# Summing two slots per matmul in the last round of a graph kernel's blocks

## The chip, the cores and the metric

The kernel runs on one core of a Trainium2 chip. The metric is device time in microseconds of one execution, and the median of several runs counts. The engines are named as in the profile: PE (TensorE, with its weight loads as PEld), DVE (VectorE), ACT (ScalarE), POOL (GpSimd) and SP (SyncE, which issues plain DMAs).

## The reference

A graph of 6250 nodes with 256 features and 100000 edges goes through two layers of pre-norm graph attention (8 heads each, with a feed-forward part of 1024) and one layer with 64 edge types (4 heads). In all three, each node gathers the keys and values of its edges' source nodes, weights the values by a softmax over its edges, and sums them. That sum is what the change touches:

```python
scores = jnp.einsum('ehd,ehd->eh', q[dst], k[src]) * scale
m = jax.ops.segment_max(scores, dst, num_segments=n)
ex = jnp.exp(scores - m[dst])
z = jax.ops.segment_sum(ex, dst, num_segments=n)
attn = ex / z[dst]
agg = jax.ops.segment_sum(attn[:, :, None] * v[src], dst, num_segments=n)
```

After it the sum is projected (`agg @ wo`), added to the node's row, normalized and, in layers 0 and 1, sent through `gelu(xn2 @ w1 + b1) @ w2`.

## The kernel before

A first stage counts and sorts: nodes are ranked by their number of edges and cut into 49 blocks of 128 nodes, one node on each partition. A layer then goes over the 49 blocks. A node's edges stand in slots; slot i of a block is one indirect DMA of POOL, which fetches for each of the 128 nodes the key and value row (2 x 256 floats) of its i-th edge's source (`gather_round`, L1260). Four slots are a chunk (`CH`), six chunks a round (`CPS`). Most blocks have a single round of three to six chunks; blocks with more than 24 edges at a node have earlier rounds, each complete, and then a last round. The slots lie in `kv`, which holds two rounds: round k + 2 may be gathered into a chunk when PE has summed that chunk of round k (`used`) and DVE has taken the chunk of round k + 1 (`taken`).

All five engines run the same loop over blocks, each with its own program order, and are tied by semaphores. The order within an iteration is written out by hand (`iteration` in each engine's part, `typed_iteration` for ACT in layer 2). In iteration b:

- DVE multiplies keys by the query, chunk by chunk (L1324; in layer 2 it adds the relation rows first, L1316), reduces to heads (L1329), takes maxima, then does `second(b-2)` (L1497), which waits for the feed-forward result (`f2`), the residual and statistics of b-1, the sum of weights, and last `weigh` (L1429), which multiplies the values of each chunk by their weights.
- PE does the first half of the feed-forward of b-2 (L1950, 32 records), turns the sums of b-1 (`turn_sums`, two transposes of `agg` on L477), does the second half (`feed_out`, L1963), the output projection of b-1 (`project_sums`), the next layer's k, v and q for b-3 (L489), turns the normalized rows (`turn_hidden`, `turn_normed`), and last runs `sums(b)`. In layer 2 there is no feed-forward, and the relation rows of the next round (`relation_rows`, L1887 to L1904) stand between.
- ACT takes the sums of b-1 out of PSUM (`take_sums`, L1643, into `agg`), loads the table and does Gelu (`hidden`, L1715), then copies the turned sums (L1647), does the exp of b, normalizations (L1720), copies to the records (L1750), and waits for the sums of b. In layer 2, copy, turned sums and the matching of types follow one another.
- POOL does a scatter of finished rows (L1224), a gather of node rows (L1240, layers 0 and 1), and then the block's gathers.

`sums` (L1866 to L1879) adds on PE by an identity matrix: a first matmul (L1869, `start=True`) brings the running sum `acc_scaled` into `ps_acc`, one matmul for each slot adds 256 columns to the same 256 columns (L1875), and a closing one of 32 columns (L1878) adds zeros and reports `summed`. `ps_acc` has 512 columns, of which 256 are in use. An f32 matmul is two records in the trace. For an earlier round `sum_out` (L1625) copies the sum back; for the last round `take_sums` does.

Of the kernel before, what the change touches and what calls it, by code (L numbers as in the profile page):

```python
# [14 lines left out]
P = 128  # L15
N = 6250
E = 100000
D = 256
# [3 lines left out]
KD = D // P  # L22
# [4 lines left out]
CH = 4  # L27
# [24 lines left out]
SCATTER_LAG = 5  # L52
STORE_LAG = 6
LIGHT = 9


def settle(eng):
# [46 lines left out]
def build(nc, x, src, dst, edge_type_64, w, out):  # L104

    with ExitStack() as ctx:
        def sb(name, shape, dt=F32):
            return ctx.enter_context(nc.sbuf_tensor(name, shape, dt))

        def pb(name, shape, dt=F32):  # L110
            return ctx.enter_context(nc.psum_tensor(name, shape, dt))
# [34 lines left out]
        ident = sb("ident", [P, P])  # L146
# [47 lines left out]
        acc = sb("acc", [P, D])  # L194
        zold = sb("zold", [P, 8])
        acc_scaled = sb("acc_scaled", [P, D])
        agg = sb("agg", [P, D])
        deg_rank = sb("deg_rank", [P, NB])[:]
        window_later = sb("window_later", [P, 2 * W], I32)
        window_at_later = sb("window_at_later", [P, 1], I32)  # L200
# [5 lines left out]
        aggT = sb("aggT", [P, KD, P])  # L206
# [14 lines left out]
        ps_t = ps_t_out[:, 0:D].rearrange("p (c n) -> p c n", c=KD)  # L221
# [4 lines left out]
        ps_acc = pb("ps_acc", [P, 512])  # L226
# [247 lines left out]
        def transposes(to, of, done):  # L474

            for c in range(KD):
                mm = nc.tensor.transpose(to[:, c, :], of[:, c * P:(c + 1) * P], ident[:])  # L477
            mm.then_inc(done, 1)
# [21 lines left out]
        with nc.Block() as block:  # L500
# [151 lines left out]
            def _(dve):  # L652
# [86 lines left out]
                def ranks():  # L739
# [3 lines left out]
                    step(nc.vector.tensor_scalar(total, total, 12582912.0, None, ALU.subtract))  # L743
                    step(nc.vector.tensor_scalar(total_in, total, -2.0, float(NB - 1 - LIGHT), ALU.mult, ALU.add))
                    step(nc.vector.scalar_tensor_tensor(out=total, in0=total, scalar=float(NB - LIGHT), in1=total_in,
                                                        op0=ALU.is_ge, op1=ALU.mult))
# [332 lines left out]
        for l in range(3):  # L1079
# [6 lines left out]
            s = dict(between, **{name: sem(f"l{l}_{name}") for name in moved_by_dma})  # L1086
# [39 lines left out]
            with nc.Block() as block:  # L1126
# [495 lines left out]
                def _(act):  # L1622
# [17 lines left out]

                    def take_sums(rounds):
                        act.wait_ge(s["summed"], rounds)
                        nc.scalar.copy(agg[:], ps_acc[:, 0:D]).then_inc(s["agg"], 1)  # L1643

                    def turn_sums(b):
                        act.wait_ge(s["aggT"], b + 1)
# [216 lines left out]

                @block.tensor
                def _(pe):
                    def sums(k, chunk0, filled):  # L1866

                        pe.wait_ge(s["scaled"], k + 1)
                        nc.tensor.matmul(ps_acc[:, 0:D], ident[:], acc_scaled[:], start=True, stop=False,  # L1869
                                         skip_group_check=True)  # L1870
                        with pe.Fori(0, filled) as c:
                            pe.wait_ge(s["weighted"], chunk0 + c + 1)
                            at = chunks[:, one((k % 2) * CPS + c), :, D:2 * D]
                            for slot in range(CH):
                                mm = nc.tensor.matmul(ps_acc[:, 0:D], ident[:], at[:, :, slot, :].rearrange(  # L1875
                                    "p a d -> p (a d)"), start=False, stop=False, skip_group_check=True)
                            mm.then_inc(s["used"], 1)
                        nc.tensor.matmul(ps_acc[:, 0:32], ident_b[:], zeros_b[:, 0:32], start=False, stop=True,  # L1878
                                         skip_group_check=True).then_inc(s["summed"], 1)  # L1879
# [25 lines left out]

                    def turn_sums(b):
                        pe.wait_ge(s["agg"], b + 1)
                        transposes(ps_t, agg, s["aggT"])

                    def project_sums(b):  # L1910
                        if typed:
# [71 lines left out]
                    def iteration(b):  # L1983
# [15 lines left out]
                        if exists(b):  # L1999
                            counts = blocks.next(b)  # L2000
                            k, chunk0, filled = last_round(counts)
# [12 lines left out]
                        if exists(b - 2) and not typed:  # L2014
                            turn_normed(b - 2)
                        if exists(b):
                            sums(k, chunk0, filled)

                    pe.sem_inc(s["used"], 2 * CPS)
                    blocks = Blocks(pe)  # L2020
# [42 lines left out]
```

## Time and profile before

| what | value |
|---|---|
| median of 3 runs | 4565.42 us (4559.7 to 4568.7) |
| span of the profiled execution | 6464.2 us |
| PE busy, share of the span | 3974.3 us, 61% |
| PEld | 2909.4 us, 45% |
| DVE | 3512.3 us, 54% |
| ACT | 1921.7 us, 30% |
| POOL | 2945.1 us, 46% |
| DMA of the gathers' queue, share of 16 engines | 40.6% |

The profiled execution has no time of its own beside its span, and its span is longer than any timed run; both numbers are used below, each under its name. Busy shares are means over the counting stage and three layers. In a row of the timeline, the bracket gives the engine's idle time before the instruction and what ended it; "issue" is a wait for nothing that the profile shows. PE's ends are modelled, so distances between starts are the safer reading.

### The profile page before, as it was taken

The numbers are of one execution on the slowest core, as the hardware profiler recorded it, in microseconds if no ns is written. First come the engines' busy times: TensorE is split into PE (matmuls) and PEld (weight loads), VectorE is DVE, ScalarE is ACT, GpSimd is POOL, SyncE is SP. The second block draws the span as 40 slices with busy tenths as digits, with TensorE's granted clock in tenths as the row PEclk, the third lists the DMA queues.
The fourth block names the chain that finished last, engine by engine and source line by source line (L and its number), as shares of the span: only waits on it lengthen the run. The fifth ranks groups of instructions, "written<-read, shape, count | busy, mean of one in ns | idle before, by whom it ended". The sixth has DMA issues, their size and how long they took to land. (4 is left out here: it accounts for less than half of the span.)

```text
span 6464.2 us, 95809 instructions
## 1 busy us (share of the span) xinstructions
PE 3974.3 (61%) x17667; PEld 2909.4 (45%) x17668; DVE 3512.3 (54%) x5215; ACT 1921.7 (30%) x4404; POOL 2945.1 (46%) x2969
## 2 busy tenths in 40 slices
PE   8555455666666666565566666666666456666556
PEld 6222343454554444444444444444444345444444
DVE  6431445554554455345555555444446577777666
ACT  3332222222222232332222222222234233333333
POOL 0230445544544444334555444444424466666554
PEclk9777777777777777777777777777787677877777
DMA  3343545555554445444555555444434456665554
GB/s 123 129 116 80 156 133 159 155 156 155 159 161 137 137 143 147 126 128 141 165 161 163 155 147 145 140 140 140 140 107 134 137 163 174 179 173 158 158 148 121
DMA packets 384173, 935.62 MB, mean 145 GB/s; under 512 B 143750, under 2 KB 156256, under 8 KB 384106
## 3 DMA queue, kind: packets, MB, share of 16 engines
q0 software_dynamic: 232080, 751.31, 40.6%
q1 hardware_dynamic: 151708, 182.79, 8.6%
q10 hardware_dynamic: 320, 0.84, 0.0%
q8 instruction: 18, 0.29, 0.0%
q14 instruction: 47, 0.38, 0.0%
HBM read 791.63 MB, written 143.30 MB: 145 GB/s over the span
## 5 line engine op out<-in xcount | busy, mean ns | idle before, releaser
L1260 POOL DMA_INDIRECT kv<-kv_dram,idx x2616 | 2592.1, 991 | 1475.8 <-issue 765.0
L1875 PE MATMUL ps_acc<-kv,ident 128*128 x5232 | 1268.4, 403 | 66.7 <-issue 59.2
L1875 PEld LDWEIGHTS ps_acc<-kv,ident 128*128 128x128 f32 x5232 | 1057.0, 204 | 272.9 <-issue 116.6
L1329 DVE TENSOR_REDUCE sc<-kv 128x32 f32 (+2 forms) x654 | 791.8, 1214 | 366.6 <-issue 351.7
L1950 PE MATMUL ps_big<-xnaT,w_ffn 128*128 128x128 f32 x3136 | 529.5, 302 | 649.2 <-issue 645.4
L1324 DVE TENSOR_TENSOR kv<-kv,ps_q 128x1024 f32 x654 | 786.3, 1215 | 230.3 <-issue 227.3
L1963 PE MATMUL ps_w<-w_ffn,shared 128*128 128x256 f32 x1568 | 558.9, 532 | 396.0 <-ACT shared L1715 336.5
L1429 DVE TENSOR_TENSOR kv<-kv,ps_q x654 | 754.8, 1216 | 49.7 <-issue 40.2
L1950 PEld LDWEIGHTS ps_big<-xnaT,w_ffn 128*128 128x128 f32 x3136 | 450.6, 210 | 699.3 <-issue 687.7
L1963 PEld LDWEIGHTS ps_w<-w_ffn,shared 128*128 128x128 f32 x1568 | 426.0, 279 | 541.3 <-ACT shared L1715 388.1
L1643 ACT COPY agg<-ps_acc 128x256 f32<-128x256 f32 x147 | 54.7, 372 | 1994.6 <-remote 1080.8
L1224 POOL DMA_INDIRECT kv_dram<-rec_out,scatter_to x98 | 100.3, 1024 | 832.2 <-issue 832.2
L1715 ACT ACTIVATE shared<-ps_big,b 128x128 f32<-128x128 f32 x784 | 213.8, 381 | 524.1 <-remote 519.5
L477 PE MATMUL ps_t<-ident,xna 128*128 128x128 f32 x392 | 96.2, 332 | 393.9 <-ACT xna L1720 190.3
L489 PE MATMUL ps_kv<-w_qkv,xnbT 128*128 128x512 f32 x588 | 333.2, 695 | 0.0
L1316 DVE TENSOR_TENSOR kv<-kv,w_ffn x218 | 265.9, 1220 | 43.5 <-issue 30.7
L1240 POOL DMA_INDIRECT rec_in<-in_x,node_at x49 | 49.9, 1019 | 472.0 <-issue 472.0
L1497 DVE TENSOR_TENSOR rec_out<-h,ps_w 128x256 f32 (+1 forms) x49 | 20.6, 421 | 448.8 <-PE ps_w L1963 395.4
L477 PEld LDWEIGHTS ps_t<-ident,xna 128*128 128x128 f32 x392 | 47.1, 157 | 457.1 <-ACT xna L1720 234.5
L1499 DVE TENSOR_TENSOR h<-h,ps_w 128x256 f32<-128x256 f32 x49 | 20.6, 421 | 417.9 <-PE ps_w L1963 388.2
L456 ACT ACT_TABLE_LOAD x96 | 123.2, 1283 | 362.8 <-DVE mv L1520 362.7
L477 PE MATMUL ps_t<-ident,agg 128*128 128x128 f32 x294 | 84.7, 361 | 220.3 <-issue 176.4
(235 smaller groups left out, 5188.7 us busy)
## 6 DMA issues: line engine op xcount, KB each, us to landing
rec_dram<-rec_out SPq DMA_DIRECT2D x98, 512.0 KB
rec_in<-rec_dram SPq DMA_DIRECT2D x98, 512.0 KB
kv<-kv_dram,idx POOLq DMA_INDIRECT x2616
rec_by_node<-rec_in SPq DMA_DIRECT2D x49, 512.0 KB
windows<-kv SPq DMA_DIRECT2D x49, 384.0 KB
kv_dram<-rec_in SPq DMA_DIRECT2D x49, 256.0 KB
rec_out<-in_x SPq DMA_DIRECT2D x48, 128.0 KB
w_ffn<-in_L_gnn_w SPq DMA_DIRECT2D x4, 1024.0 KB
```

What stands on the lines that cost most here:

```text
L456: nc.scalar.activation(sd[:], mv[:, :, 1], ACT.Sqrt, bias=eps_col[:]).then_inc(done, 1)
L477: mm = nc.tensor.transpose(to[:, c, :], of[:, c * P:(c + 1) * P], ident[:])
L489: mm = nc.tensor.matmul(to, ofT[:, c, :], wt[:, c, a:z], start=False, stop=(c == KD - 1))
L1260: pool.indirect_dma_start(kv[:, u * W + slot, :], None, kv_dram[l], bass.IndirectOffsetOnAxis(ap=idx[:, u, slot:slot + 1], axis=0)).then_i ...
L1316: nc.vector.tensor_tensor(at, at, rel_of(k, c).unsqueeze(2).broadcast_to([P, CH, H, DH]), ALU.add).then_inc(s["relk"], 1)
L1324: nc.vector.tensor_tensor(at, at, q, ALU.mult).then_inc(s["mul"], 1)
L1329: nc.vector.tensor_reduce(scw[:, slice(c * CH * H, (c + 1) * CH * H) if isinstance(c, int) else bass.ds(c * (CH * H), CH * H)].rearrange(" ...
L1429: nc.vector.tensor_tensor(at, at, wt.unsqueeze(3).broadcast_to([P, CH, H, DH]), ALU.mult).then_inc(s["weighted"], 1)
L1715: nc.scalar.activation(gT[:, f, :], ps_big[:, f // 4, (f % 4) * P:(f % 4 + 1) * P], ACT.Gelu, bias=b_1[:, l, f:f + 1]).then_inc(s["g"], 1)
L1875: mm = nc.tensor.matmul(ps_acc[:, 0:D], ident[:], at[:, :, slot, :].rearrange("p a d -> p (a d)"), start=False, stop=False, skip_group_che ...
L1950: mm = nc.tensor.matmul(to, w_1[:, c, f * P:(f + 1) * P], xnaT[:, c, :], start=(c == 0), stop=(c == KD - 1))
L1963: mm = nc.tensor.matmul(to, gT[:, f, :], w_2[:, f, :], start=False, stop=(f == KF - 1))
```

## The change

For the last round of a block, `sums` gets `slots = SIDE = 2`: each matmul reads two neighbouring slots and writes 512 columns of `ps_acc`, even slots to the left half, odd ones to the right. A chunk has two such matmuls in place of four. Earlier rounds keep one slot per matmul. The first matmul still writes the left half only, with `start=True`, and the closing one is unchanged. `take_sums` copies 512 columns into an `agg` that is twice as wide. `turn_sums` turns four pieces of 128 columns in place of two, and the two pieces that belong together go to the same place in PSUM, the second added to the first; that is where the halves are added.

In the instruction lists DVE, POOL and SP are the same before and after but for line numbers; ACT's differs in the width of that copy; PE's in the matmuls of the last rounds, the address calculation ahead of each, and the turn.

```diff
--- before.py
+++ after.py
@@ -52,6 +52,7 @@
 SCATTER_LAG = 5
 STORE_LAG = 6
 LIGHT = 9
+SIDE = 2
 
 
 def settle(eng):
@@ -194,7 +195,7 @@
         acc = sb("acc", [P, D])
         zold = sb("zold", [P, 8])
         acc_scaled = sb("acc_scaled", [P, D])
-        agg = sb("agg", [P, D])
+        agg = sb("agg", [P, SIDE * D])
         deg_rank = sb("deg_rank", [P, NB])[:]
         window_later = sb("window_later", [P, 2 * W], I32)
         window_at_later = sb("window_at_later", [P, 1], I32)
@@ -1640,7 +1641,7 @@
 
                     def take_sums(rounds):
                         act.wait_ge(s["summed"], rounds)
-                        nc.scalar.copy(agg[:], ps_acc[:, 0:D]).then_inc(s["agg"], 1)
+                        nc.scalar.copy(agg[:], ps_acc[:, 0:SIDE * D]).then_inc(s["agg"], 1)
 
                     def turn_sums(b):
                         act.wait_ge(s["aggT"], b + 1)
@@ -1863,7 +1864,7 @@
 
                 @block.tensor
                 def _(pe):
-                    def sums(k, chunk0, filled):
+                    def sums(k, chunk0, filled, slots=1):
 
                         pe.wait_ge(s["scaled"], k + 1)
                         nc.tensor.matmul(ps_acc[:, 0:D], ident[:], acc_scaled[:], start=True, stop=False,
@@ -1871,9 +1872,11 @@
                         with pe.Fori(0, filled) as c:
                             pe.wait_ge(s["weighted"], chunk0 + c + 1)
                             at = chunks[:, one((k % 2) * CPS + c), :, D:2 * D]
-                            for slot in range(CH):
-                                mm = nc.tensor.matmul(ps_acc[:, 0:D], ident[:], at[:, :, slot, :].rearrange(
-                                    "p a d -> p (a d)"), start=False, stop=False, skip_group_check=True)
+                            for slot in range(0, CH, slots):
+                                mm = nc.tensor.matmul(
+                                    ps_acc[:, 0:slots * D].rearrange("p (s d) -> p s d", s=slots), ident[:],
+                                    at[:, :, slot:slot + slots, :].rearrange("p a s d -> p (a s) d"),
+                                    start=False, stop=False, skip_group_check=True)
                             mm.then_inc(s["used"], 1)
                         nc.tensor.matmul(ps_acc[:, 0:32], ident_b[:], zeros_b[:, 0:32], start=False, stop=True,
                                          skip_group_check=True).then_inc(s["summed"], 1)
@@ -1905,7 +1908,12 @@
 
                     def turn_sums(b):
                         pe.wait_ge(s["agg"], b + 1)
-                        transposes(ps_t, agg, s["aggT"])
+                        for c in range(KD):
+                            for side in range(SIDE):
+                                at = side * D + c * P
+                                mm = nc.tensor.matmul(ps_t[:, c, :], agg[:, at:at + P], ident[:], is_transpose=True,
+                                                      start=(side == 0), stop=(side == SIDE - 1))
+                        mm.then_inc(s["aggT"], 1)
 
                     def project_sums(b):
                         if typed:
@@ -2014,7 +2022,7 @@
                         if exists(b - 2) and not typed:
                             turn_normed(b - 2)
                         if exists(b):
-                            sums(k, chunk0, filled)
+                            sums(k, chunk0, filled, SIDE)
 
                     pe.sem_inc(s["used"], 2 * CPS)
                     blocks = Blocks(pe)
```

## Rows read from the trace of the kernel before

**Rows 1.** Spans: us from first to last instruction, mean granted clock of TensorE.
```profile
core 0: 6464.2 us, clock 0.764
```

**Rows 2.** Timeline, a pause in layer 0: start, us, instruction, idle before, releaser.
```profile
2507.96 0.37 PE L1950 MATMUL ps_big<-xnaT,w_ffn 128*128 128x128 f32 x1 [1.75 <-issue]
...
2514.03 0.37 ACT L1643 COPY agg<-ps_acc 128x256 f32<-128x256 f32 x1 [18.50 <-issue]
```

**Rows 3.** Timeline, a block of layer 0 without pause and without gathers.
```profile
2618.55 0.18 PE L1878 MATMUL ps_acc<-zeros_b,ident_b 128*128 128x32 bf16 x1
...
2618.57 3.82 PE L1950 MATMUL ps_big<-xnaT,w_ffn 128*128 128x128 f32 x32
...
2619.68 0.37 ACT L1643 COPY agg<-ps_acc 128x256 f32<-128x256 f32 x1 [6.69 <-PE ps_acc L1878]
...
2621.37 2.20 ACT L1715 ACTIVATE shared<-ps_big,b 128x128 f32<-128x128 f32 x8
...
2622.23 0.38 PE L477 MATMUL ps_t<-ident,agg 128*128 128x128 f32 x2
...
2622.75 3.72 PE L1963 MATMUL ps_w<-w_ffn,shared 128*128 128x256 f32 x16
...
2626.69 0.42 DVE L1497 TENSOR_TENSOR rec_out<-h,ps_w 128x256 f32 x1 [0.49 <-PE ps_w L1963]
...
2628.53 0.19 PEld L489 LDWEIGHTS ps_kv<-w_qkv,xnbT 128*128 128x128 f32 x1 [0.24 <-issue]
...
2628.95 0.19 PEld L489 LDWEIGHTS ps_kv<-w_qkv,xnbT 128*128 128x128 f32 x1 [0.24 <-issue]
...
2632.01 0.44 PE L477 MATMUL ps_t<-ident,xna 128*128 128x128 f32 x2 [0.77 <-ACT xna L1720]
...
2633.22 7.14 PE L1875 MATMUL ps_acc<-kv,ident 128*128 x32
...
2640.19 0.18 PE L1878 MATMUL ps_acc<-zeros_b,ident_b 128*128 128x32 bf16 x1
```

**Rows 4.** Busy us of engines in a stretch, instructions, clock, DMA share, GB/s.
```profile
2618.70:2640.40 21.70, 20.87 (x108) 15.99 (x107) 15.42 (x25) 11.07 (x25) 1.00 (x1) 1.00 0.09 37
```

**Rows 5.** Timeline of PE: the sums of two other blocks of layer 0.
```profile
804.80 5.42 PE L1875 MATMUL ps_acc<-kv,ident 128*128 x24
...
1867.08 8.87 PE L1875 MATMUL ps_acc<-kv,ident 128*128 x40
```

**Rows 6.** Timeline of POOL from one block's scatter into its gathers, layer 0.
```profile
2534.20 1.03 POOL L1224 DMA_INDIRECT kv_dram<-rec_out,scatter_to  x1 [11.68 <-issue]
...
2535.66 0.96 POOL L1260 DMA_INDIRECT kv<-kv_dram,idx  x1 [0.43 <-issue]
...
2536.93 0.95 POOL L1260 DMA_INDIRECT kv<-kv_dram,idx  x1 [0.31 <-issue]
```

**Rows 7.** Groups: count, busy us, mean ns of one, idle before, releasers.
```profile
L1260 POOL DMA_INDIRECT kv<-kv_dram,idx x2616 | 2592.1, 991 | 1475.8 <-issue 765.0 <-PE ps_acc L1875 340.4 <-DVEq L1303 140.6
L1875 PE MATMUL ps_acc<-kv,ident 128*128 x5232 | 1268.4, 403 | 66.7 <-issue 59.2 <-DVE kv L1429 7.5
...
L1324 DVE TENSOR_TENSOR kv<-kv,ps_q 128x1024 f32 x654 | 786.3, 1215 | 230.3 <-issue 227.3 <-DMA kv<-kv_dram,idx 0.9 <-DVE kv L1316 0.2
...
L477 PE MATMUL ps_t<-ident,agg 128*128 128x128 f32 x294 | 84.7, 361 | 220.3 <-issue 176.4 <-ACT agg L1643 43.5
...
L1643 ACT COPY agg<-ps_acc 128x256 f32<-128x256 f32 x147 | 54.7, 372 | 1994.6 <-remote 1080.8 <-issue 745.8 <-PE ps_acc L1878 168.1
...
L1750 ACT COPY rec_out<-ps_kv 128x512 f32 x90 | 51.4, 571 | 0.0
```

**Rows 8.** The line that takes the sums: count, ns min/median/max, first and last start.
```profile
L1643 ACT COPY agg<-ps_acc x147: 353/372/375, 688.6 to 6442.0; 128x256 f32<-128x256 f32 x147
```

**Rows 9.** Timeline of layer 2: two waits, for DVE and for the normalized rows.
```profile
5566.94 0.38 ACT L1652 COPY ps_q<-rec_in 128x256 f32 x1 [2.83 <-DVE sm L1384]
...
5570.21 0.69 PE L477 MATMUL ps_t<-ident,xna 128*128 128x128 f32 x2 [4.23 <-issue]
```

## The prediction

> **What bounds the kernel now.** I first set the profiled span beside the median. The span is 6464.2 us [rows 1], the median of the three timed runs 4565.42, so the profiled execution took 1.42 times as long, and its stretches have to be sorted before anything is priced from them. The timeline shows where the surplus sits: in most blocks there is a stretch in which PE, with all data at hand, starts one instruction every one to two microseconds (1.75 us idle ahead of one matmul of L1950), and ACT takes `agg` 18.5 us after its last instruction with nothing named to wait for [rows 2]. No rule of the program makes such a pause, and PE and ACT have it alike. I count it as belonging to the profiled execution, and price everything from stretches without it.
>
> One block of layer 0 has no such pause and no gather in flight, with the clock granted in full [rows 3, 4]. There the cycle, from one block's closing matmul of the sums (L1878) to the next, is 2640.19 - 2618.55 = 21.64 us, and PE is busy 20.87 of 21.70. Read along PE: sums end, the first feed-forward half follows at once, the two transposes of `agg` at 2622.23 without a wait, the second half at 2622.75 without a wait. Now DVE: it waits 0.49 us for that second half (L1497). Then PE waits 0.77 us for the normalized rows, and the sums run 7.14 us. So with 16 gathers in a block (32 records on L1875) this chain runs through PE, and what lengthens PE ahead of the second half lengthens the cycle.
>
> Other blocks differ. I call n the number of gathers of a block; before, 2n records stand on L1875. Counting the records between closing matmuls gives for layers 0 and 1 each 9 blocks of n = 12, 18 of n = 16, 15 of n = 20, 5 of n = 24 and 2 with two rounds; a 24 (n = 12) and a 40 (n = 20) stand in [rows 5].
> POOL issues each gather 1.25 to 1.27 us after the one before [rows 6]; I read distances of starts, since the busy 0.991 us [rows 7] leaves out what lies between them. A layer has 2616 / 3 = 872 gathers [rows 7], and each block of layers 0 and 1 has two more indirect transfers of about 1.46 us [rows 6]. POOL's step is thus 16 x 1.25 + 2.92 = 22.9 us at n = 16, 17.9 at 12 and 27.9 at 20.
> DVE pays three instructions of 1.215 us (L1324, and L1329 and L1429 likewise) for each further chunk of four gathers [rows 7], 3.65 us, where PE pays eight records of 0.2156, 1.72 us (0.2156 is (8.87 - 5.42) / 16 [rows 5]). So at n = 20 DVE comes after PE by 3.65 - 1.72 - 0.49 = 1.4 us, at 24.8 us. The longest is therefore POOL at n = 16, 20 and 24, and PE only at n = 12, where its chain is 21.64 - 1.72 = 19.9 us.
> A check on POOL: 2 x (1090 + 49 x 2.92) + (1090 + 49 x 1.46) = 3628 us, and with 689 us before the first `agg` [rows 8] 4317 of 4565. Little is left for anything else, which speaks for the 1.25 us in the timed runs too.
>
> **The sums.** Each last round's n slots go from 2n narrow records to n wide ones, with as many columns in all. Narrow ones start 0.2156 us apart, so two take 0.431. No wide record of this line exists yet; the nearest are the 512-column records of L489, whose weight loads start 0.42 us apart (2628.53, 2628.95) [rows 3]. The gain is between 0 and 0.011 us for each slot, at n = 16 between 0 and 0.18 us; I take 0, since the column count is the same and the row is rounded to a hundredth. The halved weight loads give nothing by themselves: they already run under the matmuls. The address calculations that fall away belong to PE's sequencer, which runs ahead of the matmuls. A chunk's buffer is freed after its last slot, as before.
>
> **The turn.** PE gets two more transposes with their weight loads. They have 128 columns, and records of that width start 0.11 us apart (L1950: 32 in 3.82 us, the last one's tail of some 0.3 included [rows 3]), so two cost 0.22. The other bound is the mean over all pairs, pauses and slower clock included: 84.7 / 147 = 0.58 us [rows 7]. I take 0.22, from the undisturbed stretch. The Trainium skill (TensorE: Matmul & The Clock Gate, Part 4: PE-mode transpose) measured about 275 ns for a transpose in a kernel, which speaks against this change: two would be 0.55 us and the sum near 12 us in place of 5. The trace has the pair done in 0.38 us (L477 at 2622.23) [rows 3], so the row decides.
>
> **The copy.** ACT's `agg` copy goes from 256 to 512 columns: 372 to 571 ns [rows 7], 0.20 us more. In layers 0 and 1 the table load and the Gelu steps queue behind it. They start at 2621.37 while PE begins to consume at 2622.75 [rows 3], so 0.20 us is hidden by 1.1 us of room. `agg` itself is ready at 2620.05, PE wants it at 2622.23: hidden too. If that cover went, it would cost 0.20 us a block.
> In layer 2 PE has no feed-forward: sums, copy, turn, `aggT` copy and projection follow each other, so copy and turn add 0.42 us there. Behind them ACT's queue holds the type matching and the exp, PE's the relation rows. In the block shown ACT then waits 2.83 us for DVE before it goes on with L1652, and PE 4.23 us for the next sums' start [rows 9]: 0.42 goes into these waits, and DVE, which ends them, never sees it. DVE, POOL and SP get and lose no instruction.
>
> **The sum.** What remains: 2 x 9 blocks of n = 12 at 0.22 is 4.0 us; the last two cycles of layers 0 and 1, with no gathers left, 4 x 0.22 = 0.9; the tail of layer 2, 0.4. Together 5.3 us. Added to the profiled span it would be 6469.5; added to the median, 4571 us, 0.12% more. The terms come from stretches without pauses, so they carry over to the timed runs unscaled. The span of the next profile won't show them: about 6% of the instructions vanish (half of the 5232 records of L1875, as many weight loads, and address calculations, of 95809), and if the pauses go by recorded instructions, some 100 us of 1900 go with them.
>
> **Rivals.** (a) *Slower: POOL's step is shorter in the timed runs than in the profile.* At (21.64 - 2.92) / 16 = 1.17 us per gather the n = 16 blocks turn from POOL to PE. Then 36 more blocks pay 0.22 us, 7.9 us more, 4579; if the transposes also cost 0.58, all 58 pay it: 4599. The blocks of n = 20 stay out, DVE being 1.4 us later. For it: POOL's 0.3 us between gathers has no named cause. Against it: the check above. (b) *Slower: layer 2's longer chain after the sums is not hidden.* 49 x 0.42 = 20.6 us, 4586. It decides where ACT's wait for DVE falls under 0.42 us, which is nearest in light blocks, where DVE has least to do. (c) *Faster: the narrow records cost more than their columns.* Their mean is 1268.4 / 5232 = 0.242 us [rows 7], 0.027 over the steady distance. If that excess hangs on each record, half of them saves 32 x 0.027 / 2 = 0.43 us at n = 16, more than the turn's 0.22; with POOL as under (a), 58 blocks gain 0.21, 12 us: 4553. Against it: the excess is pauses and slower clock, and steady rows have none. (d) *Faster: a wide record takes about two thirds of two narrow ones.* The sums of 5.2 to 6.9 us (12 and 16 slots) would lose some 2 us, in the 22 blocks and cycles of the sum 44 us: 4526. Against it: 512 columns take 0.42 and 256 take 0.216, the plain ratio. The Trainium skill (TensorE: Matmul & The Clock Gate, Back-to-back issue gap) gives such a rule for streams of loads and matmuls, 131 ns at 512 columns and 81 at 128. By that rule wider is much cheaper per column; the rows named don't show it.
>
> **How the numbers follow.** A measurement of this kernel tells about 0.2%, 9 us, from no change. My forecast, everything but light blocks hidden, has 0.62, nearly all of it within 0.2%. Rival (a) has 0.18 and (b) 0.08, both slower. Rival (c) has 0.06 and (d) 0.02, both faster. The last 0.04 I split between the sides. So faster 0.10, same 0.60, slower 0.30. The range goes from (c) at 4553 to a little over (b), 4590; it leaves out the 4599 and the 4526.
>
> **What would show it.** Records of the sums with 512 columns 0.42 to 0.43 us apart, half as many; the turn as four records, 0.22 us longer, with the second feed-forward half starting 0.2 us later after the sums' end in the gather-free block, whose cycle becomes about 21.9 us; `agg` copies of 0.57 us; in layer 2 the waits of ACT and PE for DVE shorter by up to 0.42 us and DVE's own distance between blocks unchanged. I am wrong if DVE or POOL in the steady blocks move with PE's 0.2 us, or if wide records start closer than 0.42.

## The result and the profile after

The changed kernel takes 4571.22 us, the median of 20 runs (4566.58 to 4576.76). The kernel before took 4565.26 us in 20 runs beside them (4559.70 to 4571.48). The ratio is 1.0014, 95% interval 1.0008 to 1.0020, so the change costs about 6 us, between 3.7 and 9.1. It is slower by less than the 0.2% that the prediction called "same". One run of all those below, 4672.6 us in the kernel with the turn alone at a granted clock of 0.78, was slow and is left out of its ratio, though not of its median.

The profiled execution of the changed kernel has none of the pauses of [rows 1, 2], and neither has a second profile of the kernel before, taken later. Their spans, the changed kernel first:

```profile
core 0: 4572.6 us, clock 0.872
```
```profile
core 0: 4557.8 us, clock 0.871
```

The 6464.2 us of [rows 1] were therefore a matter of that one execution. From here on the kernel before is read in its undisturbed profile. The span in front of the blocks differs by some microseconds from execution to execution, and so do groups of blocks: a later profile of the changed kernel has 4555.8 us, less than the kernel before. So the spans themselves don't tell 6 us apart; single blocks do.

The timeline of the changed kernel in the block of layer 0 that has no gathers in flight, the counterpart of [rows 3]; columns are start, duration, instruction, and in brackets the idle time before it:

```profile
1817.69 0.18 PE L1881 MATMUL ps_acc<-zeros_b,ident_b 128*128 128x32 bf16 x1
...
1817.72 3.82 PE L1958 MATMUL ps_big<-xnaT,w_ffn 128*128 128x128 f32 x32
...
1818.84 0.59 ACT L1644 COPY agg<-ps_acc 128x512 f32<-128x512 f32 x1 [8.31 <-PE ps_acc L1881]
...
1820.74 2.17 ACT L1716 ACTIVATE shared<-ps_big,b 128x128 f32<-128x128 f32 x8
...
1821.37 0.60 PE L1914 MATMUL ps_t<-ident,agg 128*128 128x128 f32 x4
...
1822.11 3.72 PE L1971 MATMUL ps_w<-w_ffn,shared 128*128 128x256 f32 x16
...
1832.58 7.10 PE L1876 MATMUL ps_acc<-kv,ident 128*128 x16
1833.08 0.19 PEld L1876 LDWEIGHTS ps_acc<-kv,ident 128*128 128x128 f32 x1 [0.24 <-issue]
...
1833.51 0.19 PEld L1876 LDWEIGHTS ps_acc<-kv,ident 128*128 128x128 f32 x1 [0.24 <-issue]
...
1839.51 0.18 PE L1881 MATMUL ps_acc<-zeros_b,ident_b 128*128 128x32 bf16 x1
```

The turn is four records in 0.60 us; it was two in 0.38. The second feed-forward half starts 1822.11 - 1817.69 = 4.42 us after the sums' end, before 2622.75 - 2618.55 = 4.20 [rows 3]. The wide records start 0.43 us apart, as their weight loads show, and the sums take 7.10 us in place of 7.14. The cycle is 1839.51 - 1817.69 = 21.82 us, before 21.64. The Gelu steps (L1716) still begin well ahead of L1971, the longer `agg` copy in front of them notwithstanding. The row of busy times of this stretch, counterpart of [rows 4]:

```profile
1817.70:1839.52 21.82, 21.00 (x93) 13.12 (x92) 13.95 (x24) 11.23 (x25) 1.00 (x1) 1.00 0.09 36
```

PE is busy 21.00 us of it, at full clock, with 93 records in place of 108.

The groups of the changed kernel (count, busy us, mean ns of one, idle time before them and what ended it), counterparts of [rows 7]:

```profile
L1261 POOL DMA_INDIRECT kv<-kv_dram,idx x2616 | 2593.1, 991 | 884.3 <-issue 738.4 <-PE ps_acc L1876 65.1 <-DVEq L1358 36.0
L1876 PE MATMUL ps_acc<-kv,ident 128*128 x2760 | 1307.7, 633 | 12.6 <-DVE kv L1430 9.7 <-issue 2.8
...
L1914 PE MATMUL ps_t<-ident,agg 128*128 128x128 f32 x588 | 91.8, 279 | 38.2 <-ACT agg L1644 38.2
L1644 ACT COPY agg<-ps_acc 128x512 f32<-128x512 f32 x147 | 86.0, 585 | 1079.8 <-PE ps_acc L1881 725.2 <-issue 354.5
```

And the same groups of the kernel before in its undisturbed profile:

```profile
L1260 POOL DMA_INDIRECT kv<-kv_dram,idx x2616 | 2588.8, 990 | 881.7 <-issue 744.2 <-PE ps_acc L1875 59.8 <-DVEq L1357 34.4
L1875 PE MATMUL ps_acc<-kv,ident 128*128 x5232 | 1308.8, 414 | 12.0 <-DVE kv L1429 9.7 <-issue 2.2
...
L477 PE MATMUL ps_t<-ident,agg 128*128 128x128 f32 x294 | 59.1, 283 | 27.3 <-ACT agg L1643 27.3
L1643 ACT COPY agg<-ps_acc 128x256 f32<-128x256 f32 x147 | 54.8, 373 | 1081.9 <-PE ps_acc L1878 723.1 <-issue 358.7
```

Four readings. Half as many records of the sums keep PE busy for 1307.7 us, where twice as many took 1308.8: the columns are paid, not the records. The turn costs 91.8 - 59.1 = 32.7 us more in 147 blocks, 0.22 each. The copy costs 585 - 373 = 212 ns more, and PE waits for it 38.2 - 27.3 = 10.9 us longer; 10.4 of these fall into layer 2, 0.21 us for each of its 49 blocks, as much as the copy grows. And POOL, at its gathers, waits for PE only 60 to 65 us in all: nearly all its time there is gathers and the 0.26 us between them.

### The profile page after: what moved, and what is told of

It reads as the page before. It is cut to its first block and busy times, and to the rows that moved or that the text cites. A ratio compares the mean times of both kernels' runs of the same rounds, so it can differ in the third digit from the quotient of the medians.

```text
span 4572.6 us, 90217 instructions
## 1 busy us (share of the span) xinstructions
PE 3617.6 (79%) x15489; PEld 2211.9 (48%) x15490; DVE 3491.8 (76%) x5215; ACT 1952.6 (43%) x4404; POOL 2960.9 (65%) x2969
## 5 line engine op out<-in xcount | busy, mean ns | idle before, releaser
L1876 PE MATMUL ps_acc<-kv,ident 128*128 x2760 | 1307.7, 633 | 12.6 <-DVE kv L1430 9.7
L1876 PEld LDWEIGHTS ps_acc<-kv,ident 128*128 128x128 f32 x2760 | 591.7, 217 | 669.6 <-issue 650.3
L1644 ACT COPY agg<-ps_acc 128x512 f32<-128x512 f32 x147 | 86.0, 585 | 1079.8 <-PE ps_acc L1881 725.2
L1958 PE MATMUL ps_big<-xnaT,w_ffn 128*128 128x128 f32 x3136 | 374.1, 278 | 2.8 <-ACT xnaT L1709 2.8
L1958 PEld LDWEIGHTS ps_big<-xnaT,w_ffn 128*128 128x128 f32 x3136 | 357.9, 192 | 35.1 <-issue 35.1
L1971 PE MATMUL ps_w<-w_ffn,shared 128*128 128x256 f32 x1568 | 364.6, 386 | 0.1
L1971 PEld LDWEIGHTS ps_w<-w_ffn,shared 128*128 128x128 f32 x1568 | 289.8, 190 | 47.5 <-ACT shared L1716 0.5
L1870 PE MATMUL ps_acc<-acc_scaled,ident 128*128 128x256 f32 x306 | 134.6, 535 | 121.4 <-DVE acc_scaled L1394 121.4
L1716 ACT ACTIVATE shared<-ps_big,b 128x128 f32<-128x128 f32 x784 | 213.9, 381 | 3.1 <-PE ps_big L1958 1.9
L633 POOL DMA_INDIRECT node_table<-kv x49 | 47.1, 961 | 250.0 <-DVE kv L753 235.3
L490 PEld LDWEIGHTS ps_kv<-w_qkv,xnbT 128*128 128x128 f32 x588 | 112.5, 213 | 123.1 <-issue 123.1
```

The lines of the kernel that those rows point to most:

```text
L490: mm = nc.tensor.matmul(to, ofT[:, c, :], wt[:, c, a:z], start=False, stop=(c == KD - 1))
L1716: nc.scalar.activation(gT[:, f, :], ps_big[:, f // 4, (f % 4) * P:(f % 4 + 1) * P], ACT.Gelu, bias=b_1[:, l, f:f + 1]).then_inc(s["g"], 1)
L1876: mm = nc.tensor.matmul(ps_acc[:, 0:slots * D].rearrange("p (s d) -> p s d", s=slots), ident[:], at[:, :, slot:slot + slots, :].rearrange( ...
L1958: mm = nc.tensor.matmul(to, w_1[:, c, f * P:(f + 1) * P], xnaT[:, c, :], start=(c == 0), stop=(c == KD - 1))
L1971: mm = nc.tensor.matmul(to, gT[:, f, :], w_2[:, f, :], start=False, stop=(f == KF - 1))
```

## Experiments

Where times follow a ratio, it is that to the kernel before on the same chip, in 21 to 27 runs beside. Differences in us are the interval's ends times some 4560.

A table that most of this section uses: the cycle, which is the distance from one start of the sums' closing matmul to the next, in us, grouped by layer and by n, the number of gathers of the round that is summed. It is worked out from all 153 closing matmuls of one profiled execution of each kernel; where two numbers stand, they are two executions (of the kernel before, its two undisturbed ones). Medians for n = 12 show the usual block; means show what a group of blocks adds to the time.

| blocks | before | changed | six turns | POOL longer | six turns, layer 2 |
|---|---|---|---|---|---|
| layer 0, 8 of n = 12, median | 20.00, 19.96 | 20.17, 20.14 | 21.03 | 19.95 | 19.96 |
| layer 1, 8 of n = 12, median | 20.46, 20.44 | 20.61, 20.61 | 21.50 | 20.45 | 20.43 |
| layer 0, 18 of n = 16, median | 21.77, 21.71 | 21.91, 21.94 | 22.91 | 21.74 | 21.69 |
| layer 0, 18 of n = 16, mean | 22.54, 22.60 | 22.73, 22.55 | 22.90 | 23.00 | 22.60 |
| layer 1, 18 of n = 16, median | 22.18, 22.17 | 22.33, 22.32 | 23.27 | 22.18 | 22.18 |
| layer 1, 18 of n = 16, mean | 22.64, 22.74 | 22.66, 22.77 | 23.45 | 23.12 | 22.66 |
| layer 0, 15 of n = 20, mean | 27.61, 27.61 | 27.60, 27.48 | 27.64 | 28.09 | 27.65 |
| layer 2, 8 of n = 12, mean | 19.25, 19.21 | 19.84, 19.81 | 20.40 | 19.71 | 20.31 |
| layer 2, 18 of n = 16, mean | 23.12, 23.21 | 23.12, 23.12 | 23.23 | 23.21 | 23.21 |

**The kernel before once more (e1_before_again).** No edit.

> The kernel before, unchanged, for a second trace of it. Both theories: no difference in time. If the pauses of the first trace belong to that execution alone, the span is now near 4563 us and no stretch has PE waiting 1 to 2 us for nothing named. Forecast's theory (POOL bounds blocks of 16, 20 and 24 gathers in layers 0 and 1, PE those of 12): blocks of 16 run longer than the gather-free block's 21.64 us, near POOL's 22.9. Rival a (PE bounds blocks of 16 too): they run at 21.6 to 21.7 us.

Measured: 4559.64 us in the one run, span 4557.8. It gave the undisturbed trace above. Its blocks of n = 16 decide nothing by themselves: in layer 0 their median is 21.77 us, near rival (a)'s 21.6 to 21.7, and their mean 22.54, nearer POOL's 22.9.

**The turn alone.** The sums stay narrow, and each piece is turned twice, the second turn overwriting the first:

```diff
-                        transposes(ps_t, agg, s["aggT"])
+                        for c in range(KD):
+                            for _ in range(2):
+                                mm = nc.tensor.transpose(ps_t[:, c, :], agg[:, c * P:(c + 1) * P], ident[:])
+                        mm.then_inc(s["aggT"], 1)
```

> The kernel before with each of the two pieces of the sums turned twice to the same place: the two added transposes alone, sums and copy as before. Forecast's theory: +5 us over the kernel before (22 cycles at 0.22), 4570. Rival a: blocks of 16 pay as well, 58 cycles at 0.22, +13 us. Rival b (layer 2's chain): up to +11 more.

Measured: 4563.23 us, ratio 1.0012 [1.0003, 1.0022], +1.4 to +10 us. Its turn is again four records in 0.60 us, and the gather-free cycle of layer 0 is 1830.74 - 1808.87 = 21.87 us, 0.23 over the kernel before. Rival (a)'s +13 lies outside.

**The copy alone.** The left half is copied twice, so ACT writes 512 columns; turned as before:

```diff
-        agg = sb("agg", [P, D])
+        agg = sb("agg", [P, 2 * D])
...
-                        nc.scalar.copy(agg[:], ps_acc[:, 0:D]).then_inc(s["agg"], 1)
+                        nc.scalar.copy(agg[:].rearrange("p (s d) -> p s d", s=2),
+                                       ps_acc[:, 0:D].unsqueeze(1).broadcast_to([P, 2, D])).then_inc(s["agg"], 1)
```

> The kernel before with ACT's copy of the sums 512 columns wide (the left half written twice), sums and turn as before: the 0.20 us of the copy alone. Forecast's theory: 0 to +0.5 us over the kernel before. Rival b (layer 2's chain not hidden): 49 blocks at 0.20, +10 us.

Measured: 4556.23 us, ratio 0.9998 [0.9989, 1.0008], -5 to +4 us. The copy takes 586 ns, and in layers 0 and 1 the median cycles of n = 12 and n = 16 stay within 0.05 us (gather-free 21.64). The copy is hidden there. Rival (b)'s +10 for layer 2 lies outside.

**The wide sums alone.** Summed as in the changed kernel, but only the left half is copied and turned, so the odd slots' share is left out of the output (against the kernel before; `sums` itself is as in the changed kernel):

```diff
-                        nc.scalar.copy(agg[:], ps_acc[:, 0:D]).then_inc(s["agg"], 1)
+                        nc.scalar.copy(agg[:, 0:D], ps_acc[:, 0:D]).then_inc(s["agg"], 1)
...
-                            sums(k, chunk0, filled)
+                            sums(k, chunk0, filled, SIDE)
```

> Only the wide sums: copy and turn as before, so the odd slots' half is left out of the result and never added. Forecast's theory: 0, at most -2 us (22 cycles at up to 0.18 us would be -3). Rival c (the records' excess halves): 58 blocks at 0.43 us, -25 us. Rival d (a wide record two thirds of two narrow ones): -44 us or more.

Measured: 4555.28 us, ratio 0.9994 [0.9985, 1.0003], -7 to +1 us. The gather-free cycle is 1831.49 - 1809.89 = 21.60, against 21.64, and the blocks of n = 12 of layer 0 have a median of 19.94. So the wide records give back some 0.04 us a block. The -25 us of rival (c) and the -44 of rival (d) lie outside.

**The change in layers 0 and 1 only, and in layer 2 only.** The number of slots that are added side by side is chosen by layer (the second kernel has the condition the other way round), and copy and turn follow it (against the changed kernel):

```diff
+            side_of = SIDE if not typed else 1
...
-                            sums(k, chunk0, filled, SIDE)
+                            sums(k, chunk0, filled, side_of)
```

> The whole change in layers 0 and 1; layer 2 as in the kernel before (narrow records, one copy of 256 columns, two transposes). My theory: the time lost lies in the PE-bound blocks of layers 0 and 1, 18 blocks of n = 12 and four last cycles, so this kernel loses nearly all that the changed kernel loses, 4 to 6 us over the kernel before. Rival (b), the longer chain of layer 2 is what costs: it would lose about nothing here (0 to 1 us). Since the wide records alone gave some 0.04 us a block back, an amount nearer 4 than 6 fits my theory too.

> The whole change in layer 2 only; layers 0 and 1 as in the kernel before. My theory: copy and turn go into waits for DVE that are there anyway, so between 0 and +0.5 us. Rival (b), 49 blocks pay 0.42 us: +20 us; if only the light blocks pay, some +5. The cycles of layer 2 come in steps of about 2 us, so a single execution may be off by one or two such steps either way without that meaning anything; the median over the rounds decides.

Measured: layers 0 and 1 only 4557.01 us, ratio 1.0005 [0.9996, 1.0014], -2 to +6 us; layer 2 only 4558.73, ratio 1.0003 [0.9994, 1.0012], -3 to +5 us. Rival (b), 20 us in layer 2, is excluded. How the 6 us divide between the two is not told by these times: each alone is within its uncertainty of nothing. The cycles tell it, below.

**Six turns.** The turn alone again, with `range(6)` in place of `range(2)`: ten transposes more than before in every block.

> The kernel before with each piece of the sums turned six times over in place of once: ten more transposes, 10 x 0.11 = 1.1 us more on PE in each block, nothing else changed (each turn overwrites the one before, so the result is the same). It asks how many blocks follow PE. My theory: PE bounds the 18 blocks of n = 12 and the four last cycles, 22 x 1.1 = 24 us in layers 0 and 1; the blocks of n = 16 have POOL's step of 22.9 us against PE's then 22.7, so they just hide it; layer 2 hides it in its waits for DVE. Rival (a), PE bounds n = 16 too: 58 x 1.1 = 64 us. If layer 2's chain is not hidden either, up to 49 x 1.1 = 54 us more on each of these.

Measured: 4602.59 us, ratio 1.0093 [1.0078, 1.0109], +36 to +50 us. That is neither the 24 of my theory nor the 64 of rival (a). By the table, the 16 blocks of n = 12 in layers 0 and 1 grow by 1.03 to 1.06 each, 17 us, as expected. The blocks of n = 20 stand still. Those of n = 16, which I had expected to hide it, grow too, in the mean by 0.36 us in layer 0 and 0.81 in layer 1: 18 x 0.36 + 18 x 0.81 = 21 us. The eight blocks of n = 12 in layer 2, put at nothing, grow by 1.15 to 1.19 each, 9 us. Together this is 47 us, inside the interval. How n = 16 grows, the starts of closing matmuls in layer 0 show. First the kernel before:

```profile
1583.11 0.18 PE L1878 MATMUL ps_acc<-zeros_b,ident_b 128*128 128x32 bf16 x1
...
1604.75 0.18 PE L1878 MATMUL ps_acc<-zeros_b,ident_b 128*128 128x32 bf16 x1
...
1626.85 0.18 PE L1878 MATMUL ps_acc<-zeros_b,ident_b 128*128 128x32 bf16 x1
...
1651.47 0.18 PE L1878 MATMUL ps_acc<-zeros_b,ident_b 128*128 128x32 bf16 x1
```

Then the kernel with six turns:

```profile
1590.30 0.18 PE L1878 MATMUL ps_acc<-zeros_b,ident_b 128*128 128x32 bf16 x1
...
1613.20 0.18 PE L1878 MATMUL ps_acc<-zeros_b,ident_b 128*128 128x32 bf16 x1
...
1636.16 0.18 PE L1878 MATMUL ps_acc<-zeros_b,ident_b 128*128 128x32 bf16 x1
...
1659.07 0.18 PE L1878 MATMUL ps_acc<-zeros_b,ident_b 128*128 128x32 bf16 x1
```

Before, the distances are 21.64, 22.10 and 24.62: PE's own cycle, and now and then a longer one. DVE's wait for gathered rows in the first and in the third of them (total us, times, longest):

```profile
DVE kv L1324 <- DMA kv<-kv_dram,idx: 0.5, 1, 0.5
...
DVE kv L1324 <- DMA kv<-kv_dram,idx: 2.4, 1, 2.4
```

PE in its turn waits 0.8 and 2.6 us for the normalized rows; the other 1.2 us of the third are a granted clock of 0.93 in place of 1.00, at which PE is busy 22.07 us in place of 20.82. The mean of the 18 is 22.54. With six turns the distances are 22.90, 22.96, 22.91: PE's chain, now longer than 22.54, sets every block. So a mean of about 22.55 us belongs to POOL, and PE has 22.55 - 21.65 = 0.9 us of room in layer 0. In layer 1 PE's own cycle is 22.18 and the mean 22.64, room 0.46 (0.56 by the other execution).

**POOL longer.** The kernel before with one more instruction of POOL ahead of the gathers of each round, on a spare tile, and a wait for its end behind them:

```diff
+        spare = sb("spare", [P, 2 * D], I32)
...
+                            nc.gpsimd.iota(spare[:], pattern=[[1, 2 * D]], base=0, channel_multiplier=0).then_inc(s["spare"], 1)
                             pick(pool, k % 2, lambda u: gather_round(u, k, chunks_left))
                             pool.nop()
+                            spared.wait()
+                            settle(pool)
```

> The kernel before with one more instruction on POOL ahead of each round's gathers: numbers written over 512 columns of a spare tile that nobody reads. From rows of the kernel before (229 ns for 128 columns, 118 for one) it takes about 0.56 us, with a hand-over as between gathers up to 0.85; I take 0.6. It asks how many rounds follow POOL. My theory: POOL bounds the rounds of n = 16, 20, 24 and the rounds of the blocks that have two, 40 and more in each of layers 0 and 1, so these two layers grow by some 80 x 0.6 = 48 us, and the blocks of n = 12 don't grow (POOL has 2 us of room there). Layer 2 has 51 rounds, and adds between 0 and 31 us. So +48 to +79 in all. Rival (a), PE bounds n = 16: layers 0 and 1 grow by 44 x 0.6 = 26 us only.

Measured: 4598.01 us, ratio 1.0082 [1.0062, 1.0101], +28 to +46 us. The group of the added instruction:

```profile
L1290 POOL IOTA spare<- 128x512 int32 x153 | 88.5, 578 | 27.9 <-DMA idx<-slot_index 26.4
```

The blocks of n = 20 grow by 0.48 us in layer 0 and 0.43 in layer 1, so that is what it comes to on the path, less than its 0.58 us of busy time. The blocks of n = 16 grow by about as much in the mean (0.46 and 0.48, by the other execution 0.40 and 0.38), although their medians stay; in layers 0 and 1 the blocks of n = 12 don't grow. With the trace of six turns this settles rival (a): in n = 16 POOL sets the pace in the mean, PE only the single block. My 48 us for layers 0 and 1 took 0.6 for the 0.48, and counted rounds that hardly follow: n = 16 and n = 20 add some 29 us in the two layers, the five blocks of n = 24 only 1 to 3 us a layer, and the blocks with two rounds nothing to be seen.

**Six turns in layer 2 only.** As six turns, with `range(6 if typed else 1)`.

> The kernel before with each piece of the sums turned six times over in layer 2 only: ten more transposes in each block there, about 1.1 us on PE (each turn overwrites the one before). It asks which blocks of layer 2 have a chain from sums to turn to relation rows on the path. As predicted, all of layer 2 hides the longer chain: 0 us. Rival (b), no block hides it: 49 x 1.1 = 54 us. A middle theory formed from the run with six turns everywhere, whose light blocks of layer 2 (n = 12, eight of them) grew by 9 us together while those of n = 16, 20 and 24 stood still: the light blocks alone pay, 8 to 10 us, plus 1.1 in the tail.

**Both kernels once more on that chip.** No edits.

> The changed kernel once more, on the same chip as the other two. My theory, from the runs so far: +2.6 us in the 16 blocks of n = 12 of layers 0 and 1 (0.16 each), some 0.6 where no gathers are left, 0.4 in the tail, and, by the middle theory, 0.4 in each of the eight light blocks of layer 2, 3.4 together: 4 (without them) to 7 us over the kernel before. The blocks of n = 16 keep their mean of 22.5 to 22.7 us, their shortest cycles 0.15 to 0.2 us longer.

> The kernel before once more, for a second undisturbed trace of it beside the other two: the light blocks of layer 2 at a mean of 19.2 to 19.5 us with shortest cycles of 17.9 us, if the 18.3 us of the changed kernel there comes from the change.

Measured: six turns in layer 2 4570.31 us, ratio 1.0015 [1.0006, 1.0024], +3 to +11 us; the changed kernel 4568.56, ratio 1.0014 [1.0005, 1.0023], +2 to +10 us; the kernel before 4561.99 in its one run, its median in all runs there 4562.06. With ten more transposes in every block of layer 2 the eight blocks of n = 12 grow by 1.06 to 1.10 us, the 18 of n = 16 by nothing to be seen. That is what the middle theory gave: the light blocks of layer 2 pay, the other 40 or so don't. But they don't pay evenly: with six turns all but the first take 20.4 to 20.5 us, where short cycles of 17.9 and longer ones stood before.

The same light blocks in the kernel before (third profile), again starts of closing matmuls:

```profile
3294.58 0.18 PE L1878 MATMUL ps_acc<-zeros_b,ident_b 128*128 128x32 bf16 x1
...
3314.53 0.18 PE L1878 MATMUL ps_acc<-zeros_b,ident_b 128*128 128x32 bf16 x1
...
3332.43 0.18 PE L1878 MATMUL ps_acc<-zeros_b,ident_b 128*128 128x32 bf16 x1
```

And in the changed kernel on the same chip:

```profile
3294.70 0.18 PE L1881 MATMUL ps_acc<-zeros_b,ident_b 128*128 128x32 bf16 x1
...
3313.00 0.18 PE L1881 MATMUL ps_acc<-zeros_b,ident_b 128*128 128x32 bf16 x1
...
3334.92 0.18 PE L1881 MATMUL ps_acc<-zeros_b,ident_b 128*128 128x32 bf16 x1
```

The short cycle was 3332.43 - 3314.53 = 17.90 us and is now 3313.00 - 3294.70 = 18.30. The four profiles in which layer 2 is copied and turned as before and POOL does nothing more have a shortest cycle of 17.87 to 17.90 there, the turn alone and the copy alone 18.11 each, the whole change 18.30. Longer cycles, up to 22 us, stand between the short ones in all of them; the mean of the eight is 19.21 to 19.45 in those four profiles, 19.77 to 19.84 in the three with the whole change. What releases the long ones was not tried; POOL's added instruction moves that mean as well (19.71), so it hangs not on the chain of PE and ACT alone.

Inside such a short cycle, the kernel before, ACT and DVE:

```profile
3321.80 1.15 ACT L1676 ACTIVATE shared<-shared 128x512 bf16<-128x512 bf16 x2
3322.08 0.26 DVE L1384 TENSOR_TENSOR sm<-sm,mrun 128x100 f32<-128x100 f32 x1
...
3323.14 0.27 ACT L1659 ACTIVATE ps_q<-sm 128x100 f32<-128x100 f32 x1
...
3323.44 0.26 DVE L1389 TENSOR_REDUCE zrun<-ps_q 128x4 f32<-128x100 f32 x1 [0.42 <-ACT ps_q L1659]
```

And the changed kernel:

```profile
3302.02 0.26 DVE L1385 TENSOR_TENSOR sm<-sm,mrun 128x100 f32<-128x100 f32 x1
...
3302.40 1.15 ACT L1677 ACTIVATE shared<-shared 128x512 bf16<-128x512 bf16 x2
...
3303.74 0.27 ACT L1660 ACTIVATE ps_q<-sm 128x100 f32<-128x100 f32 x1
...
3304.04 0.26 DVE L1390 TENSOR_REDUCE zrun<-ps_q 128x4 f32<-128x100 f32 x1 [1.09 <-ACT ps_q L1660]
```

ACT's last exp of the type matching (L1676, now L1677) ends after DVE's `sm` in both. ACT goes on without a wait, and it is DVE that waits for ACT's exp of the scores (L1659, now L1660): 0.42 us before, 1.09 now. From the sums' closing matmul that exp starts 3323.14 - 3314.53 = 8.61 us later before, 3303.74 - 3294.70 = 9.04 now: 0.43 more, the copy's and the turn's 0.42, and the next sums come as much later.

A long cycle of the same blocks goes otherwise. In those that begin at 3332.43 and at 3313.00 (20.28 and 21.92 us long) ACT does wait for `sm`, with a copy that stands ahead of the exp; first the kernel before, then the changed one:

```profile
3342.20 0.38 ACT L1652 COPY ps_q<-rec_in 128x256 f32 x1 [1.36 <-DVE sm L1384]
...
3322.81 0.38 ACT L1653 COPY ps_q<-rec_in 128x256 f32 x1 [0.96 <-DVE sm L1385]
```

That is 9.77 and 9.81 us after the closing matmul: the wait is 0.40 us shorter, and the exp comes no later. So in a short cycle the 0.42 is paid, and in such a long one it goes into the wait. What DVE waits for that exp in all eight blocks together (total us, times, longest), in the kernel before, the changed one, and with six turns in layer 2:

```profile
DVE zrun L1389 <- ACT ps_q L1659: 2.7, 7, 0.5
...
DVE zrun L1390 <- ACT ps_q L1660: 5.9, 7, 1.9
...
DVE zrun L1389 <- ACT ps_q L1659: 10.6, 8, 1.8
```

The four profiles without the longer chain have 2.7 to 3.9, the three with the whole change 5.2 to 5.9, in the mean 2.4 more. In the other blocks of layer 2 this wait adds up to 13.6 or 13.7 us in all of these.

## Why the prediction was right, and where its steps were not

The forecast was 4571 and 5.3 us for the change; measured are 4571.22 and 6.0. In layers 0 and 1 the mechanism (PE's chain grows by the turn, the rest is covered by POOL) held. The 5.3 us were partly made up of the wrong places: by the cycles some 2 us too much stood in layers 0 and 1, and some 3 to 4 us of layer 2 were missing. That the sum came within 0.7 us of the measured difference is therefore luck, and the interval of 3.7 to 9.1 would not tell it from 4 or 8.

**The pauses** of [rows 2] belonged to that execution: right, 4557.8 us of span without them against 6464.2. Pricing from stretches without pauses carried over unscaled, as said. That the next profile would still have pauses, some 100 us fewer, was not borne out: it had none. The check on POOL was weaker than it said, since its 689 us before the first `agg` came from the profile with the pauses; undisturbed they are 593, which leaves some 340 us for other things and not 250.

**The sums**: 0 was taken, bounds 0 to 0.011 us a slot. The wide sums alone give 0.04 us a block, at n = 16 0.0025 a slot: inside, near the value taken. Rival (c), an excess on each record, falls by the groups: 1307.7 us against 1308.8 for half the records. Of the reason given against it, "pauses and slower clock", the pauses are wrong: the undisturbed profile has the excess too (1308.8 / 5232 = 0.250 us a record). The slower clock holds. Two stretches of the undisturbed profile (length, PE busy and records on L1875, PEld, granted clock):

```profile
1112.08:1115.50 3.42, 3.42 (x9) 2.70 (x9) 0.50 0.90 303
1826.70:1830.15 3.45, 3.45 (x18) 3.04 (x17) 1.00 0.57 228
```

At a granted clock of 0.50 half as many records fit as in full. Of the distances from one of these records to the next that are under 0.5 us, some 4300 lie wholly in stretches at full clock (0.217 us in the mean) and some 630 in stretches at 0.50 (0.427). By these the slower clock makes some 130 of the 1308.8 - 5232 x 0.2156 = 181 us of excess. Rival (d) falls with the wide records' 0.43 us. The rule of the Trainium skill that stood beside it (TensorE: Matmul & The Clock Gate, Back-to-back issue gap), 131 ns at 512 columns against 81 at 128, is not borne out by these f32 records: twice the columns take twice the time.

**The turn**: 0.22 us, measured 0.22 (0.60 for 0.38 us in the gather-free block, 32.7 us over 147 blocks). The upper bound of 0.58 had pauses in it: undisturbed it is 59.1 / 147 = 0.40 us a pair. The 275 ns for a transpose that the Trainium skill gives (TensorE: Matmul & The Clock Gate, Part 4: PE-mode transpose) would have made it 0.55; the rows decide for 0.22.

**The blocks of n = 12**: the mechanism was right, the sizes a little high. There are 8 of them in each of layers 0 and 1, not 9, since the first round of a layer has 8 gathers. Each pays 0.15 to 0.18 us, because the wide sums give 0.04 back. That is 16 x 0.16 = 2.6 us, where 18 x 0.22 = 4.0 stood. The timeline of three closing matmuls of layer 0, the changed kernel:

```profile
676.40 0.18 PE L1881 MATMUL ps_acc<-zeros_b,ident_b 128*128 128x32 bf16 x1
...
696.56 0.18 PE L1881 MATMUL ps_acc<-zeros_b,ident_b 128*128 128x32 bf16 x1
...
716.75 0.18 PE L1881 MATMUL ps_acc<-zeros_b,ident_b 128*128 128x32 bf16 x1
```

Distances 20.16 and 20.19; the two blocks in the kernel before have 19.96 and 19.92. Of the 0.9 us for cycles without gathers 0.3 is seen, 0.18 in layer 0 and 0.13 in layer 1 (22.18 to 22.31); the cycles across a change of layer differ by microseconds between executions and show nothing of this size.

**The blocks of n = 16, 20 and 24**: hidden by POOL, as forecast, at n = 16 and 20; their means don't move with the change beyond what two executions differ by, and POOL's added instruction moves them. For n = 16, six profiles without the longer turn have a mean of 22.56 us in layer 0 and 22.70 in layer 1, the four with it 22.59 and 22.77; the differences come to some 2 us over 36 blocks. For n = 24 POOL's instruction shows only in part, and what sets these blocks is open. Rival (a) falls. But the room was over-sized. POOL's step at n = 16 is 22.55 us, not 22.9, and in layer 1 PE's cycle is 22.18, not 21.64, which I had taken from layer 0 for both. The room is 0.9 and 0.46 us, not 1.3: enough for 0.2, not for the 1.1 of six turns, where my own expectation missed 21 us for this reason.

**The copy in layers 0 and 1**: hidden, as forecast; doubling it alone leaves the medians of n = 12 and n = 16 where they were.

**Layer 2**: this is the step that was wrong, in part. "0.42 goes into these waits, and DVE, which ends them, never sees it" was read from [rows 9], one block of n = 20, of the profile with the pauses, in which ACT waits 2.83 us for DVE. Where DVE has many gathers to work on that holds, and the waits do shrink. ACT's waits for `sm` ahead of that copy, in layer 2 alone (total us, times, longest), in the changed kernel:

```profile
ACT ps_q L1653 <- DVE sm L1385: 175.4, 41, 12.5
```

In the kernel before:

```profile
ACT ps_q L1652 <- DVE sm L1384: 194.1, 40, 13.1
```

That is 18.7 us less, near 0.42 for each of some 40 blocks (190.5 to 194.1 in the four profiles without the longer chain, 168.8 to 176.6 in the three with it), and DVE's own wait for the exp stays the same there. In the eight blocks of n = 12 only some of the long cycles have such a wait to shrink. In the short ones DVE waits for ACT, the whole 0.42 is paid, and DVE does see it: "DVE's own distance between blocks unchanged" does not hold there. DVE's waits for the exp grow by 2.4 us in these eight blocks. The difference of the means of their cycles, about 0.5 us in each (0.32 to 0.63 by the ends), makes some 4 us; what makes up the rest of it, another order of short and long cycles or the scatter between executions, is not shown. Rival (b) named this place ("nearest in light blocks") and priced 49 blocks; about 8 pay.

So the 6 us are, by the cycles: 2.6 in n = 12 of layers 0 and 1, 0.3 without gathers, 2.4 to 4 in the light blocks of layer 2, some 0.3 in its last short round (4 gathers: 12.99 to 13.15 us in profiles without the change in layer 2, 13.38 to 13.40 with it), and 0.4 behind the last closing matmul, the tail of the forecast (22.43 and 22.45 us before, 22.86 and 22.88 in the changed kernel). The sum of 6.0 to 7.6 lies inside both measured intervals. How much of it sits in layer 2 rests on cycles of single executions and on the six turns in layer 2. The layer as a whole, from layer 1's last closing matmul to its own, takes 1371.4 to 1377.3 us in the four profiles without the change there and 1367.7 to 1379.9 in the three with it, so its total doesn't show the difference; and the two kernels with half the change each are too near nothing to confirm the division by time.

## What to carry to other kernels

Merging matmuls into wider ones saved next to nothing here (0.04 us a block), since f32 records cost their columns and the weight loads ran beside them; two further transposes and a longer copy per block were what was left of the change. Before calling a longer chain hidden, look for the wait that hides it in the lightest blocks too, because the engine that ends the wait in a heavy block may be the one that waits in a light block. Room against another engine's step is a mean over blocks: test it by lengthening each of the two engines once and seeing which means follow.

## What the runs showed that was not expected

One profiled execution of the kernel before had a span of 6464.2 us, two later ones 4557.8 and 4560.1, and two of the changed kernel 4572.6 and 4555.8; the pauses of [rows 2] came up in none of the later ones. The blocks of n = 16 in layer 0 don't run at one pace: most take PE's 21.65 us and some 22 to 26, and only the mean of 22.55 is POOL's; stretching PE's chain to 22.90 makes all of them even. In layer 2 short and long cycles alternate (17.90 and about 20 us in the light blocks), and what decides between them is open. The blocks of n = 16 in layer 2 keep a mean of 23.1 to 23.2 us both with ten more transposes and with POOL's added instruction, so neither PE's chain nor POOL sets them.
